# Hybrid attention layer on eight cores: a reordered projection block, the first unit's loads issued behind it, row copies moved from GpSimd to ScalarE and DMA, and six local maxima ahead of the bias turn

**Trace summary.** The page is one execution under the profiler, slowest core; times in us unless marked ns, Lnnn a source line. Parts: engine busy times, 40 slices in busy tenths (PEclk is TensorE's granted clock), DMA queues, the critical chain, the costliest instruction groups (busy, mean ns, idle before and its releaser), DMA issues. The chain is left out here.

```text
span 780.8 us, 19896 instructions; the slowest of 8 cores (771.5 to 780.8 us)
## 1 busy us (share of the span) xinstructions
PE 648.4 (83%) x6504; PEld 358.5 (46%) x6504; DVE 504.6 (65%) x1142; ACT 382.0 (49%) x715; POOL 112.7 (14%) x217
## 2 busy tenths in 40 slices
PE   2990367999999999999999998689575899998667
PEld 2540332645545454554545444368433345453156
DVE  3475699777878888787876663054555877772042
ACT  1232600455666667666666678522141166566521
POOL 3044750020201202120020202100100000000000
PEclk9885556789999999999999999899878699999979
DMA  7745351411323333332310000080004103000000
GB/s 171 161 117 140 66 87 30 74 38 32 58 53 47 65 93 56 90 57 54 46 45 5 3 4 2 22 172 10 0 14 106 50 1 89 7 2 2 1 0 28
DMA packets 29201, 40.89 MB, mean 52 GB/s; under 512 B 11136, under 2 KB 21728, under 8 KB 27520
## 3 DMA queue, kind: packets, MB, share of 16 engines
q1 hardware_dynamic: 29040, 39.59, 24.4%
q0 software_dynamic: 64, 0.03, 0.1%
HBM read 29.14 MB, written 5.77 MB: 45 GB/s over the span
## 5 line engine op out<-in xcount | busy, mean ns | idle before, releaser
L1126 ACT ACTIVATE A_probs<-A_psum 128x512 f32<-128x512 f32 x384 | 218.8, 602 | 119.8 <-PE A_psum L1029 65.3
L1208 DVE TENSOR_REDUCE A_max<-A_psum 128x1 f32<-128x512 f32 (+3 forms) x304 | 186.8, 653 | 40.0 <-PE A_psum L955 23.0
L950 PE MATMUL A_psum<-K,Q 128*128 128x512 bf16 (+3 forms) x384 | 116.7, 347 | 10.5 <-DVE A_max L1208 8.3
L2278 DVE TENSOR_REDUCE B_max<-B_psum 128x1 f32<-128x512 f32 x128 | 81.0, 685 | 22.7 <-PE B_psum L2126 21.6
L1029 PE MATMUL A_psum<-Q,K 128*128 128x512 bf16 x256 | 93.9, 386 | 2.0 <-ACT A_probs L1126 1.9
L2260 ACT ACTIVATE B_probs<-B_psum 128x512 f32<-128x512 f32 x128 | 72.0, 596 | 43.9 <-PE B_psum L2126 43.2
L1069 PE MATMUL A_psum<-A_probs,Vf 128*32 128x256 f32 x1024 | 72.7, 391 | 0.0
L950 PEld LDWEIGHTS A_psum<-K,Q 128*128 128x128 bf16 x384 | 35.1, 99 | 67.6 <-issue 53.1
L1204 DVE TENSOR_REDUCE A_max<-A_psum 128x4 f32<-128x512 f32 x64 | 41.3, 686 | 22.5 <-PE A_psum L940 22.5
L2126 PE MATMUL B_psum<-B_Kb,B_Q 128*128 128x512 bf16 (+3 forms) x128 | 46.3, 361 | 9.2 <-PEq L1776 6.3
L2126 PE MATMUL B_psum<-B_Q,B_Kb 128*128 128x512 bf16 (+3 forms) x128 | 42.6, 339 | 5.5 <-ACT B_probs L2260 4.9
(11 more groups left out here) (286 smaller groups left out, 1121.0 us busy)
## 6 DMA issues: line engine op xcount, KB each, us to landing
Q<-qd SPq DMA_DIRECT2D x48, 128.0 KB
Q<-A_biasT SPq DMA_DIRECT2D x8, 512.0 KB, 4.4
qd<-p_split SPq DMA_DIRECT2D x4, 768.0 KB, 4.5
Qc<-qd SPq DMA_DIRECT2D x48, 64.0 KB
B_Dk<-in_b_dk SPq DMA_DIRECT2D x8, 384.0 KB
K<-kd SPq DMA_DIRECT2D x48, 48.0 KB
B_Q<-qbd SPq DMA_DIRECT2D x24, 64.0 KB, 2.3
X<-in_x SPq DMA_DIRECT2D x4, 256.0 KB, 4.1
```

Source lines behind the costliest of these rows:

```text
L950: last = nc.tensor.matmul(o[:, g, :], Q[p][:, 0, g0 + g, P * t:P * t + P], K[p][:, 0, PAD + lo:PAD + lo + n], start=(g == 0), stop=True, s ...
L1126: nc.scalar.activation(probs[:, k % NP, :], psum[:, SCORE_BANK + k % SCORES, :], ACT.Exp, scale=SCALE_A).then_inc(s_p, 1)
L1208: op = nc.vector.reduce_max(dst, src[:, 0:ng * n].rearrange("p (g k) -> p g k", g=ng), AX)
L2278: nc.vector.reduce_max(mx[:, kh, g, qt:qt + 1], src, AX).then_inc(s_rf, 1)
```

**Old kernel.**

| | before |
|---|---|
| time, median of 3 runs | 776.81 us (776.46 to 779.22) |
| profiled execution | 782.3 us, span of its slowest core 780.8 us |
| spans of the cores | 771.5 to 780.8 us |
| busy in the span: PE, DVE, ACT, POOL | 83%, 65%, 49%, 14% |
| fine maxima on DVE, 128x512 (L1208), mean of one | 653 ns |
| window maxima on DVE, 128x512 (L1204), mean of one | 686 ns |
| exponential of a bank on ACT (L1126), mean of one | 602 ns |

**Computes.**

```python
# 32 query heads in 8 groups of 4, 8 key heads, head width 8; blocks of 16 keys, window 64
ck = relu(kb @ k_cw1 + k_cb1) @ k_cw2 + k_cb2      # compressed keys, one for each block
cv = relu(vb @ v_cw1 + v_cb1) @ v_cw2 + v_cb2
csim = where(cmask, q @ ck.T * SCALE, NEG);  c_out = softmax(csim) @ cv
imp = softmax(mean over the group of csim);  sel_idx = top_k(imp, 8)
rq, rk = rope(q), rope(k)
f_out = softmax(fsim over the selected blocks and the own block) @ v
s_out = softmax(ssim over the window of 64) @ v
gates = sigmoid(x @ w_gate + b_gate)
out = (gates[0] * c_out + gates[1] * f_out + gates[2] * s_out) @ w_out
```

**Patch.** Projection block: the order of the work on TensorE, ScalarE, VectorE and GpSimd is changed, so that the compressed keys and values come ahead of the fourth query group. The gate exponential runs early, its "+1" on GpSimd, and its reciprocal is taken unit by unit in attention A. The parts of query groups 2 and 3 lie in the memory of weights that are loaded later. `load_unit(0)` and the wait for the last query writes leave the block: unit 0's loads are issued first in attention A's block. Attention A: the spare rows of buffers 1 and 2 are no longer cleared by GpSimd; the first loads of these buffers bring 16 zero rows instead of 2. The constant rows of buffer 2 are copied by ScalarE and no longer by GpSimd. In the first round, six window maxima and no longer three stand ahead of "turn bias".

```diff
+def zero_rows_of(u):
+    return R_BLK - R_MAX if 1 <= u < NBUF else 2
@@ load_compressed
-    sp.dma_start(U["Qc"][R_MAX:R_MAX + 2], I["zero_rows"].bitcast(BF16)[0:2]).then_inc(sem, 16)
+    n = zero_rows_of(u)
+    sp.dma_start(U["Qc"][R_MAX:R_MAX + n], I["zero_rows"].bitcast(BF16)[0:n]).then_inc(sem, 16)
@@ project_a, sync
                 write_queries(3)
-
-                sp.wait_ge(s_kd, 32)
-                load_unit(sp, I, S, A, 0)
                 sp.wait_ge(s_vs, 32)
                 sp.wait_ge(A["s_cmp"], 16 * 6)
                 sp.wait_ge(A["s_vc"], 16 * 2)
-                for f in range(2):
-                    sp.wait_ge(A["s_qd"][f], 32)
@@ project_a, steps of TensorE
-                                         "K0", "KS0", "K1", "KS1", *q_pe[0], *q_pe[1], "ct0", "ct1", *q_pe[2],
-                                         "h0", "h1", *q_pe[3], "ck", "cv"])
+                                         "K0", "KS0", "K1", "KS1", *q_pe[0], "ct0", "ct1", *q_pe[1], "h0", "h1",
+                                         *q_pe[2], "ck", "cv", *q_pe[3]])
@@ project_a, scalar
+                sc.wait_ge(dve.sem, dve.at(0, "g11"))
+                g = GT[:].rearrange("p u t c -> p (u t c)")
+                nc.scalar.activation(g, g, ACT.Exp, scale=-1.0).then_inc(s_gate, 1)
...
                 key_part(0)
-                plain(0)
+                plain_high(0)
                 key_part(1)
-                plain(1)
-                roped(0)
-                plain(2)
-                roped(1)
+                plain_middle(0)
+                plain_high(1)
+                roped_high(0)
+                roped_middle(0)
                 for kind in range(2):
                     sc.wait_ge(pe.sem, pe.at(0, f"h{kind}"))
                     nc.scalar.activation(h1[:, kind, :], bank(H_BANK + kind), ACT.Relu,
                                          bias=b1[:, kind:kind + 1]).then_inc(act.sem, 1)
-                plain(3)
-                roped(2)
-                sc.wait_ge(dve.sem, dve.at(0, "g11"))
-                g = GT[:].rearrange("p u t c -> p (u t c)")
-                nc.scalar.activation(g, g, ACT.Exp, scale=-1.0).then_inc(s_gate, 1)
-                roped(3)
+                plain_middle(1)
+                plain_high(2)
+                roped_high(1)
+                roped_middle(1)
+                plain_middle(2)
+                roped_high(2)
+                plain_high(3)
+                roped_middle(2)
+                plain_middle(3)
+                roped_high(3)
+                roped_middle(3)
@@ project_a, vector
+                ve.wait_ge(s_kvr, 16)
+                for lo in (HA, 0):
+                    nc.vector.tensor_copy(kvh[:, lo:lo + HA],
+                                          kvr[:, :, DA * lo:DA * (lo + HA)].rearrange("r t (h d) -> r h t d", d=DA)
+                                          ).then_inc(dve.sem, 1)
                 rope_products(0)
+                ve.wait_ge(s_w["comp"], 11 * 16)
+                for kind in range(2):
+
+                    ve.wait_ge(pe.sem, pe.at(0, f"ct{kind}"))
+                    nc.vector.tensor_tensor(xT[:, kind], bank(CT_BANK + kind).rearrange("p (h r) -> p h r", h=HA),
+                                            pos[:, kind].unsqueeze(2).broadcast_to([P, HA, NBLK]),
+                                            ALU.add).then_inc(dve.sem, 1)
...
                 rope_products(2)
                 plain_low(2)
-                rope_products(3)
-                plain_low(3)
...
-                nc.vector.tensor_scalar(g, g, 1.0, None, ALU.add).then_inc(s_gate, 1)
-                ve.wait_ge(s_gate, 2)
-                nc.vector.reciprocal(g, g).then_inc(s_gate, 1)
+                rope_products(3)
+                plain_low(3)
@@ project_a, gpsimd
+                nc.gpsimd.tensor_scalar(g, g, 1.0, None, ALU.add).then_inc(s_gate, 1)
+                for i in range(3):
+                    roped(i)
+                    roped_parts(i)
...
                 for half in range(2):
                     nc.gpsimd.dma_start(A["Vc"][NBLK * half:NBLK * half + NBLK, half, :, 0:DA], cv[:]).then_inc(A["s_vc"], 16)
+                roped(3)
+                roped_parts(3)
@@ plan
-EARLY = 3
+EARLY = 6
@@ attention_a, sync
-                sp.wait_ge(s_clear, 3)
+                sp.wait_ge(A["s_kd"], 32)
+                load_f(0)
                 load_c(1)
                 bias_rows(0)
@@ attention_a, scalar
-                        if (tag, u) == ("imp", 0):
-                            copy_rows("K")
-                            copy_rows("Q")
+                        if tag == "imp" and u < 2:
+                            copy_rows(u + 1, "K")
+                            copy_rows(u + 1, "Q")
+                        elif (tag, u) == ("turn max1", 0):
+                            copy_rows(2, "Qc")
@@ attention_a, vector
                         split_max(u)
+                        ve.wait_ge(A["s_gate"], 2)
+                        nc.vector.reciprocal(GT[:, u, :], GT[:, u, :]).then_inc(A["s_gate"], 1)
@@ attention_a, gpsimd
-                for U in units[1:]:
-                    for name in ("Qc", "Q"):
-                        clear_rows(nc.gpsimd, U, name, s_clear)
...
-                            later_rows()
```

More of the change, by code:

```diff
@@ L183, in load_unit @@
                      .broadcast_to([DA, 2, GA * N])).then_inc(sem, 16)
-    sp.dma_start(U["Q"][R_MAX:R_MAX + 2].rearrange("r z g t -> r z (g t)"),
-                 I["zero_rows"].bitcast(BF16)[0:2].rearrange("r g t -> r (g t)").unsqueeze(1)
-                 .broadcast_to([2, 2, GA * N])).then_inc(sem, 16)
+    n = zero_rows_of(u)
+    sp.dma_start(U["Q"][R_MAX:R_MAX + n].rearrange("r z g t -> r z (g t)"),
+                 I["zero_rows"].bitcast(BF16)[0:n].rearrange("r g t -> r (g t)").unsqueeze(1)
+                 .broadcast_to([n, 2, GA * N])).then_inc(sem, 16)
     for row, part in enumerate(K_PARTS):
@@ L254, in project_a @@
         s_vs = sems("p1_shifted_values")
-        s_kd = sems("p1_keys_written")
-        s_gate = sems("p1_gate_steps")
+        s_kd = A["s_kd"]
+        s_gate = A["s_gate"]
         s_cls = sems("p1_cleared")
@@ L260, in project_a, with parts @@
         pe = Steps(sems("p1_pe_steps"), ["T00", "T01", "T10", "T11", "TM00", "TM01", "TM10", "TM11",
-                                         "K0", "KS0", "K1", "KS1", *q_pe[0], *q_pe[1], "ct0", "ct1", *q_pe[2],
-                                         "h0", "h1", *q_pe[3], "ck", "cv"])
+                                         "K0", "KS0", "K1", "KS1", *q_pe[0], "ct0", "ct1", *q_pe[1], "h0", "h1",
+                                         *q_pe[2], "ck", "cv", *q_pe[3]])
         act = Steps(sems("p1_act_steps"), ["T00", "T01", "T10", "T11", "vk00", "vk01", "vk10", "vk11",
-                                           "kh0", "kh1", *q_act[0], "km0", "km1", *q_act[1], "rh0", "rm0",
-                                           *q_act[2], "rh1", "rm1", "relu0", "relu1", *q_act[3], "rh2", "rm2",
-                                           "rh3", "rm3"])
+                                           "kh0", "kh1", "qh0", "km0", "km1", "qm0", "qh1", "rh0", "rm0",
+                                           "relu0", "relu1", "qm1", "qh2", "rh1", "rm1", "qm2", "rh2", "qh3", "rm2",
+                                           "qm3", "rh3", "rm3"])
         dve = Steps(sems("p1_dve_steps"), ["g00", "g01", "g10", "g11", "kc0", "ks0", "ka0", "kc1", "ks1", "ka1",
[L268 to L272, removed]
+                                           "ke0", "ke1", "gk", "gv", "c0", "e0", "s0", "xt0", "xt1", "kl0", "kl1",
+                                           "l0", *q_dve[1], *q_dve[2],
+                                           "cka", "ckm", "ckh", "ckr", "ckmid", "cklo", "cva", *q_dve[3]])
+        pool = Steps(sems("p1_pool_steps"), ["vt0", "vt1"] + [x for i in range(4) for x in (f"rq{i}", *q_pool[i])])
         def bank(n):
             return psum[:, n, :]
+        def parts(i):
+            return split[:, i] if i < 2 else G["late"][:, i - 2]
         TM_BANK, Q_BANK, CT_BANK, H_BANK = 4, [4, 6, 2, 6], 0, 4
@@ L337, in write_queries @@
                     sp.dma_start(S["qd"][:, f * P:f * P + P, GRP * n:GRP * n + GRP].rearrange("s p t -> p s t"),
-                                 split[:, i]).then_inc(A["s_qd"][f], 16)
+                                 parts(i)).then_inc(A["s_qd"][f], 16)
                 write_queries(0)
@@ L397, in queries @@
                         last.then_inc(pe.sem, 1)
[L398 to L402, removed]
+                te.wait_ge(act.sem, act.at(0, "vk01"))
+                te.wait_ge(dve.sem, dve.at(0, "g01"))
+                queries(0)
                 for kind in range(2):
@@ L410, in _ @@
                     last.then_inc(pe.sem, 1)
-                queries(2)
+                te.wait_ge(act.sem, act.at(0, "vk11"))
+                te.wait_ge(dve.sem, dve.at(0, "g11"))
+                queries(1)
```

(70 more changed lines are left out.)

20 lines of the change are left out of this document (4 added, 16 removed).

**Effect.** New time over old: 0.9877, so faster.

The changed kernel takes 767.65 us (median of 4 runs, 766.72 to 769.15) against 776.84 us: ratio 0.9877, 95% interval 0.9857 to 0.9898, so 9.2 us or 1.2% faster. The profiled execution took 766.72 us, its slowest core (core 0) 765.2 us.

The account below looks back on a forecast made before the run. The serial chain between the projections and the first score bank was taken to set the end. The terms -6 - 2.5 + 1 = -7.5 us gave 769.3 us, with 764 to 775 us for eight times in ten.

Parts of the forecast that it names:

- That this stretch sets the end: Between the projections and the first score bank nothing else fills the time, so the serial chain there sets the end.
- The last rotary part and the loads, about 4 us sooner: End of projection block: last rotary part near 64.5 us, not 68.6; unit 0's loads issued near 66.5 us, not 70.6.
- Leaving the block 12 us sooner counts only partly: TensorE can begin unit 0's compressed products near 66.5 us, not 78.5, but loads land near 86.5 us, not 90.7.
- the larger zero loads cost nothing: Loads of zero rows in attention A: the larger ones find idle queues; no time charged.
- The first fine maximum 6 us sooner: Unit 0 in attention A: the first fine maximum moves from 103.4 to about 97.5 us, counted as -6 us.
- The selection is ready when the loads land: Ahead of unit 0's bias turn: selection is ready by the time the loads land, near 86.5 us; no separate term.
- Three more maxima ahead of the turn cost 2 us: Before unit 0's bias turn: three more local maxima at 0.69 us each cost about 2 us, part of it waited anyway.
- GpSimd's copies give back 2.5 us: Unit 0's fine maxima: without GpSimd's row copies, beside which a 32-column VectorE pass took 2.97 us, about 2.5 us return.
- The reciprocals by unit cost 1 us: VectorE stream: the gate reciprocal of 4.95 us, formerly off the path, is cut into eight pieces; 1 us charged.
- The other way, 781 us: Last query group no earlier, loads land at 92 us, maxima cost 2 us, reciprocals 5 us; chance of slower 0.05.

**Why the prediction was right, and where its steps missed.**

The prediction was 769.3 us, a sum of -6 (an earlier first fine maximum), -2.5 (no copies on GpSimd) and +1 us (reciprocals by unit), and the kernel took 767.65 us, 9.2 us less than before. The main causes are two, and each was run alone. The reordered projection block alone made the kernel 0.61% faster (ratio 0.9939, 0.9886 to 0.9991), because the last query parts are done and unit 0's loads issued about 5 us sooner. Taking the clears and copies from GpSimd alone made it 0.67% faster (0.9933, 0.9896 to 0.9969), because they no longer hold short VectorE passes on the path. Together that is 1.28%, and the whole change measured 1.23%. Between cores at a granted clock of 0.91 and more, the spans fell by 5.6, 4.7 and 9.9 us (from 774.3 us). The total came out better than its steps: one term was too small, one was a cost that did not show, and the largest, 6 us, does not follow from its own parts.

**That this stretch sets the end: right.** Between the projections and the first score bank nothing else fills the time. The first score bank starts 9.75 us sooner (138.69 to 128.94 us, median of the cores), and the way from there to the end is 636.0 and 635.6 us.

**The last rotary part and the loads, about 4 us sooner: right, a little small.** From the first rotary pass over the keys to the last rotary part the block's chain fell from 39.66 to 35.36 us, and unit 0's loads were issued 4.8 us sooner. By the traces nearly all of it is ScalarE's order. Before, on one core, the last group's cast began 4.33 us after its input was ready, and now it begins 0.1 us after. Of the 4.33, 2.0 us were the gate exponential with its table load, as predicted, and 2.3 us a cast of the group ahead, which waited for GpSimd. That the compressed keys now come ahead of the last group did not make the group's rotary sum earlier (31.07 us behind the first rotary pass over the keys before, 31.4 after). No run has the exponential moved alone.

**Leaving the block 12 us sooner counts only partly: right, and it is less than partly.** The compressed products did start 12.2 us sooner. With the loads put back inside the block they started about 6 us later again, and the window products, which wait for the loads, did not move (84.1 against 84.4 us on one core each); the kernel's ratio was 0.9870 against 0.9877. The loads took 19 to 20 us from first issue to first use before and after (medians), and set this part. That the larger zero loads cost nothing was assumed: this stretch is 0.7 us longer in the changed kernel and 1.3 us with GpSimd's work away alone, but it varies by 1.4 us between two kernels with the same loads, so no cost is shown and none is excluded.

**The first fine maximum 6 us sooner: the number is right by luck in part.** The steps named are loads that land 4.2 us sooner and a bias turn up to 2 us later, which makes 2.2 to 4.2 us and not 6. Measured are 6.15 us: the first window product starts 3.5 us sooner, and the rest lies behind it.

**The selection is ready when the loads land: right, but what its lateness had cost was left out.** Before, the bias turn waited for the selection, which was ready 3.3 us behind the first window product, and a clear on GpSimd had held the threshold pass of that selection for 2.47 us in place of 0.17. In the changed kernel the selection is ready 5.9 us ahead of that product. This is the missing part of the 6 us: the first fine product comes 2.0 us sooner behind the first window product (12.53 to 10.51). Taking the work from GpSimd is enough for it, with 10.26 us and the projection block unchanged. The earlier start of the compressed products may be enough as well, since it is worth more than the hold; GpSimd's work kept with the block left early was not run.

**Three more maxima ahead of the turn cost 2 us: wrong as a cost of the kernel.** They delay the turn by 1.9 us (1.25 to 3.17 us behind the first window product). But the remaining maxima and the compressed ones of unit 1 stand before the first fine maximum in either order and cover the bias rows' way: with three maxima only, the first fine product came 0.3 us sooner, the fine maxima took 0.4 us longer, and the first score bank came at the same distance from the first window product (44.6 us in both). The prediction priced a delay where something else ended last.

**GpSimd's copies give back 2.5 us: right mechanism, a little small.** The fine maxima took 33.32 us before and 30.05 us after, 3.3 us. With GpSimd's work away alone it was 2.9 us, the length of the hold (3.04 us in place of 0.18); the other 0.4 comes with the six maxima and is paid ahead of the first fine product. A control shows the mechanism: the same copies, back on GpSimd, cost nothing where VectorE read PSUM (30.34 us), and 4.2 us where three short SBUF passes fell into them (34.54 us), each of which ended within 0.05 us of a copy's end. Between cores at a granted clock of 0.91 and more the spans of these two kernels are 763.7 and 769.4 us.

**The reciprocals by unit cost 1 us: no sign of it.** Each piece takes 0.74 us in the VectorE stream, but the part from the first score bank on, where seven of the eight lie, was 636.0 us before and 635.6 after. A run with the reciprocals moved alone was not made.

**The other way, 781 us, did not come**: it has the last query group written no earlier than before, but the last query part ended at 62.5 us against 67.2 (median of the cores).

**What to carry to other kernels.**

A VectorE pass over a few columns that takes several us is a sign to look at GpSimd's timeline. The profile shows the hold as busy time and not as a wait. If both end together, move GpSimd's long copy to a moment when VectorE reads PSUM, or to ScalarE or DMA. Price a step put ahead of another by what ends last behind both, not by its own length: here 1.9 us of delay cost nothing, and 12 us of earlier start bought nothing, since loads that took 19 to 20 us landed last. When an instruction begins late, look first at what stands ahead of it in its engine's own order: the last cast had its input ready for 4.3 us. Comparing one stretch over all eight cores (the fine maxima agree within 0.8 us), or the spans of cores at one clock, told kernels apart that wall times with intervals of 0.4% and more could not.

**What the runs showed of the hardware.**

A GpSimd instruction can hold a VectorE instruction of 8 to 32 columns for its whole remaining length: a TENSOR_SCALAR took up to 3.61 us in place of 0.17. Which one is caught varies from core to core, and the loss hardly does: the fine maxima took 33.3 to 33.9 us on the eight cores before. Held were TENSOR_SCALAR, beside clears and copies, and SCALAR_TENSOR_TENSOR with two inputs from SBUF, beside copies alone (0.19 us inside a clear). Maxima from PSUM were never held (0.68 to 0.69 us inside a copy), nor was a TENSOR_REDUCE that reads SBUF (0.67 to 0.68 us inside a copy or a clear).

Unit 0's loads are six transfers of 128 KB and six of 48 KB, all of 8 rows, and one of zero rows. Stretches of before (core 3) and of the changed kernel (core 0) behind their issue; the last three columns are the granted TensorE clock, the DMA engines' busy share and GB/s. Loads of unit 1's compressed queries, of 8 rows too, were on their way in part of both stretches.

```profile
76.00:86.00 10.00, 3.89 (x64) 3.49 (x64) 5.96 (x13) 6.44 (x4) 8.06 (x4) 0.50 0.51 64
```

```profile
70.00:78.00 8.00, 0.00 (x0) 0.00 (x0) 5.02 (x33) 7.04 (x3) 1.38 (x2) 0.62 0.57 62
```

A little over half of the engines' time is used, at 62 to 64 GB/s. Between 30 and 40 us on core 3 before, when mostly constants were loaded, the DMA moved 218 GB/s. The Trainium skill, page "DMA: Bandwidth & Descriptors", section "Why a DMA increments its semaphore by 16 and not by 1", says that the slowest dimension of the access patterns sets how many engines a transfer uses: the largest number up to 16 that divides it on both sides, which for 8 rows is 8 of 16. The share of 0.51 agrees; that more rows in one transfer would shorten the 20 us was not tried.
